# Small products moved between the attention units, cross attention two turns behind, more block buffers

### Which function is being tuned?

```python
def reference(x, ctx, mask, ...):             # x [64,128,128], ctx [64,120,128]
    x = x + xattn_L0(ctx, ctx, layernorm(x))  # one head of width 128
    x = x + ffn_L0(layernorm(x))              # self attention, 16 heads of width 8; q, k, v from
                                              # weights mixed per sequence out of the top 2 of 4 experts
    x = x + xattn_L1(layernorm(x), ctx, mask) # cross attention, 16 heads of width 8, 120 keys, mask
    x = x + ffn_L1(layernorm(x))              # each token: top 2 of 8 experts, gelu MLP, hidden 256
    return x

scores = einsum("bhqd,bhkd->bhqk", q, k) / sqrt(8)
out = softmax(scores) @ v
```

### What was edited?

The steps without units are gone. Each of 16 slots of a cycle now has, beside its unit, a first and a second small task, and nearly all of these use one PSUM bank (psA). A cycle holds groups at six depths: the self units of group t run in slots 8 to 15, their tails in the next cycle, and the cross units of group t - 2 in slots 0 to 7. In self units all eight exponents of a unit read PSUM with the row maximum as bias; before, VectorE subtracted the maximum for four heads and ScalarE took those four in one instruction. Keys are moved out of PSUM once by ScalarE, and GpSimd makes the four masked copies; queries of the self attention go to ScalarE. The expert blocks have five row buffers and four weight sets, and the hidden activations lie in the key buffer, which is free by then.

```diff
 SLOTS = 2 * UNITS
+ROWS = 5
+SETS = 4
+Groups = namedtuple("Groups", "t a x c d e")
 BANKS = 3
-TASKS = {"ctx": 0, "x": 1, "keys": 2, "vals": 3, "queries": 4, "scores": 5, "exps": 6, "turn": 7, "sum": 8,
-         "x1": 11, "gate": 13, "weigh": 14, "x3": 16, "route": 17}
-CUT = SLOTS + 8
-
-
-def unit(k, groups):
-
-    if 0 <= k < SLOTS:
-        w, n = 1 - k // UNITS, k % UNITS
-        if groups[w] is not None:
-            return w, n
+
+
+def unit(k, G):
+
+    if 0 <= k < UNITS and G.d is not None:
+        return 1, G.d, k
+    if UNITS <= k < SLOTS and G.c is not None:
+        return 0, G.c, k - UNITS
+    if -UNITS <= k < 0 and G.x is not None:
+        return 0, G.x, k + UNITS
     return None
...
+def ending(k, later, G):
+
+    for b in range(GROUP):
+        first = 2 * b + 5 + later
+        if G.d is not None and k == first:
+            return 1, G.d, b
+        if G.c is not None and k == UNITS + first:
+            return 0, G.c, b
+        if G.x is not None and k == UNITS + first - SLOTS:
+            return 0, G.x, b
     return None
...
-            iteration(1, 2, 1, 0, 3, 0, CUT)
-            with eng.Fori(2, NG - 2) as t:
-                iteration(t - 1, t, t - 1, t - 2, t + 1, CUT, STEPS)
-                iteration(t, t + 1, t, t - 1, t + 2, 0, CUT)
-            iteration(NG - 3, NG - 2, NG - 3, NG - 4, NG - 1, CUT, STEPS)
-            iteration(NG - 2, NG - 1, NG - 2, NG - 3, None)
...
+        def groups(t):
+
+            def only(g):
+                return g if not isinstance(g, int) or 0 <= g < NG else None
+
+            return Groups(t, only(t + 1), only(t - 1), only(t), only(t - 2), only(t - 3))
+
+        def cycles(eng, cycle):
+
+            for t in range(-1, 3):
+                cycle(groups(t))
+            with eng.Fori(3, NG - 1) as t:
+                cycle(Groups(t, t + 1, t - 1, t, t - 2, t - 3))
+            for t in range(NG - 1, NG + 3):
+                cycle(groups(t))
...
-        X = [sb(f"X{i}", [P, GROUP, P]) for i in range(5)]
+        X = [sb(f"X{i}", [P, GROUP, P]) for i in range(4)]
...
-        kb_b = sb("kb_b", [P, GROUP, 4])
+        kev = [sb(f"kev{i}", [P, GROUP, P]) for i in range(2)]
...
-        rw = [sb(f"rw{i}", [P, 2, WIDE]) for i in range(3)]
-        we = [[sb(f"we{i}{k}", [P, HID + FC * P + FC]) for k in range(2)] for i in range(3)]
+        rw = [sb(f"rw{i}", [P, 2, WIDE]) for i in range(ROWS)]
+        we = [[sb(f"we{i}{k}", [P, HID + FC * P + FC]) for k in range(2)] for i in range(SETS)]
...
-        hid = [[sb(f"hid{i}{k}", [P, FC, 2 * P]) for k in range(2)] for i in range(2)]
+        hid = [[km[0][:, 2 * i + k].rearrange("p (f u) t -> p f (u t)", f=FC) for k in range(2)] for i in range(2)]
...
@@ -477,13 +501,14 @@
             for i in range(BLOCKS):
                 row, high, low = (sp.value_load(tab_i[0:1, k, i:i + 1], min_val=0, max_val=most)
                                   for k, most in enumerate((DUMMY, E1 - 1, E1 - 1)))
-                if i >= 3:
-                    sp.wait_ge(by_p, 2 * (i - 2))
-                    sp.wait_ge(by_s, i - 2)
-                sp.dma_start(rw[i % 3][:], block_at(row)).then_inc(row_in[i % 3], 16)
+                if i >= ROWS:
+                    sp.wait_ge(by_s, i - ROWS + 1)
+                sp.dma_start(rw[i % ROWS][:], block_at(row)).then_inc(row_in[i % ROWS], 16)
+                if i >= SETS:
+                    sp.wait_ge(by_p, 2 * (i - SETS + 1))
                 for k, e in enumerate((high, low)):
-                    sp.dma_start(we[i % 3][k][:], d["experts"][bass.ds(e, 1), :, :]
-                                 .rearrange("o p c -> p (o c)")).then_inc(we_in[i % 3], 16)
+                    sp.dma_start(we[i % SETS][k][:], d["experts"][bass.ds(e, 1), :, :]
+                                 .rearrange("o p c -> p (o c)")).then_inc(we_in[i % SETS], 16)
...
+            def mask_keys(w, nk, done, ready, g, name, many):
+
+                for b in range(GROUP):
+                    gp.wait_ge(ready, at(g, name, b + 1 if many else 1))
+                    nc.gpsimd.tensor_tensor(
+                        km[w][:, b, :, 0:nk],
+                        kev[w][:, b, 0:nk].rearrange("p (o t) -> p o t", o=1).broadcast_to([P, 4, nk]),
+                        rmask[:].rearrange("p (r o) -> p r o", o=1).broadcast_to([P, 4, nk]),
+                        ALU.mult).then_inc(done, 1)
+
+            def cycle(G):
...
-                        gp.wait_ge(mzs, at(c, "mzs", 1))
+                    if c is not None and k == 7:
+                        mask_keys(0, TOK, k_s, ke_s, c, "ke_s", True)
...
+                    if k == 14:
+                        copies(x, c, a)
...
-            def probabilities(t, d_, w, n):
-
-                i = number(w, n)
+            def probabilities(w, g, n):
+
+                i = num(w, g, n)
                 nk = (TOK, KEYS)[w]
-                act.wait_ge(pt_p, at(t, "pt_p", i - 1))
-                act.wait_ge(sd_s, at(t, "sd_s", i + 1))
-                nc.scalar.activation(pr[i % 2][:, 0:4, 0:nk], sd[i % 2][:, :, 0:nk], ACT.Exp)
+                act.wait_ge(pt_p, nn(i - 1))
                 if w == 0:
-                    act.wait_ge(nm_s, at(t, "nm_s", 2 * i + 2))
+                    act.wait_ge(nm_s, 2 * i + 1)
+                    for r in range(4):
+                        h = n % 2 * HALF + r
+                        last = nc.scalar.activation(pr[n % 2][:, r, 0:nk],
+                                                    score_bank(w, n, 0)[:, r * nk:(r + 1) * nk],
+                                                    ACT.Exp, bias=nm[w][:, n // 2, h:h + 1])
+                    last.then_inc(sd_s, 1)
+                    act.wait_ge(nm_s, 2 * i + 2)
                 else:
-                    act.wait_ge(nf_s, at(d_, "nf_s", 2 * n + 2))
+                    act.wait_ge(sd_s, i + 1)
+                    nc.scalar.activation(pr[n % 2][:, 0:4, 0:nk], sd[n % 2][:, :, 0:nk], ACT.Exp)
+                    act.wait_ge(nf_s, at(g, "nf_s", 2 * n + 2))
                 for r in range(4):
                     h = n % 2 * HALF + 4 + r
-                    last = nc.scalar.activation(pr[i % 2][:, 4 + r, 0:nk],
+                    last = nc.scalar.activation(pr[n % 2][:, 4 + r, 0:nk],
                                                 score_bank(w, n, 1)[:, r * nk:(r + 1) * nk],
                                                 ACT.Exp, bias=nm[w][:, n // 2, h:h + 1])
                 last.then_inc(pr_s, 1)
...
+                if c is not None and k == 5:
+                    act.wait_ge(q_p, at(c, "q_p", 1))
+                    act.wait_ge(bc_s, at(c, "bc_s", 3))
+                    for b in range(GROUP):
+                        nc.scalar.activation(qg[0][:, b, :], psA[:, b * P:(b + 1) * P], ACT.Identity,
+                                             bias=bcs[:, b:b + 1], scale=float(DH) ** -0.5).then_inc(q_s, 1)
+                if c is not None and k == 6:
+                    act.wait_ge(k_p, at(c, "k_p", 1))
+                    for b in range(GROUP):
+                        nc.scalar.activation(kev[0][:, b, :], psA[:, b * P:(b + 1) * P], ACT.Identity,
+                                             bias=bc[:, b, 1:2]).then_inc(ke_s, 1)
...
-                        dve.wait_ge(pr_s, at(t, "pr_s", i - 1) if i else at(t, "pr_s", 0))
+                    if h == 0 and w == 1:
+                        dve.wait_ge(nf_s, at(g, "nf_s", 2 * n + 1))
+                        dve.wait_ge(pr_s, nn(i - 1))
 
                         nc.vector.tensor_tensor(
-                            sd[i % 2][:, :, 0:nk], src,
+                            sd[n % 2][:, :, 0:nk], src,
                             m.rearrange("p (h o) -> p h o", o=1).broadcast_to([P, 4, nk]),
                             ALU.add).then_inc(sd_s, 1)
                 if w == 1:
-                    dve.wait_ge(nf_s, at(d_, "nf_s", 2 * n + 2))
+                    dve.wait_ge(nf_s, at(g, "nf_s", 2 * n + 2))
                 if w == 1 and half == 1:
                     nc.vector.tensor_scalar(ew0[:, b, :], nm[w][:, b, :], MASKED, None, ALU.add).then_inc(ew_v, 1)
...
+            def cycle(G):
+                for k in range(SLOTS):
+                    now = unit(k, G)
+                    if now is not None:
+                        scores(*now)
+                    end = ending(k, 0, G)
                     if end is not None:
-                        heads_back(t, *end)
-                    end = ending(k, 1, groups)
+                        heads_back(*end)
+                    end = ending(k, 1, G)
                     if end is not None:
-                        pe.wait_ge(at_s, at(t, "at_s", batch(*end) + 1))
+                        pe.wait_ge(at_s, tail(*end) + 1)
                         nc.tensor.transpose(psX[:, 0:P], att[:].rearrange("p h c -> p (h c)"),
                                             ident[:]).then_inc(at_p, 1)
-                    now = unit(k - 2, groups)
```

(251 more changed lines are left out.)

676 lines of the change are left out of this document (303 added, 373 removed).

### What does the profiler show before the change?

How to read it: one execution, slowest core, us unless ns; L and a number is a source line. 1 busy time by engine, 2 the same in 40 slices (tenths; PEclk the granted TensorE clock), 3 DMA queues, 4 the chain that set the end, 5 groups by cost and what they waited for, 6 DMA issues and landing times. The chain is left out here.

```text
span 2464.3 us, 38506 instructions
## 1 busy us (share of the span) xinstructions
PE 1724.0 (70%) x11832; PEld 1157.8 (47%) x11832; DVE 1359.5 (55%) x3869; ACT 1144.2 (46%) x2895; POOL 541.9 (22%) x831
## 2 busy tenths in 40 slices
PE   3777769686786869687776968779835555555555
PEld 2444445354444545354544535445424555555555
DVE  3578677686867767686867768687621111111111
ACT  1565647474565647465564746557512222222221
POOL 2012130313213130321313031221211111111112
PEclk9788879697888869697887969788757777777777
DMA  1000000000000000000000000000033222222221
GB/s 54 9 9 10 18 18 5 17 5 17 9 14 19 7 17 5 17 5 17 9 17 17 5 17 5 13 9 10 9 117 110 86 87 86 87 88 86 86 78 65
DMA packets 65415, 83.59 MB, mean 34 GB/s; under 512 B 18282, under 2 KB 34982, under 8 KB 65280
## 3 DMA queue, kind: packets, MB, share of 16 engines
q1 hardware_dynamic: 58368, 69.41, 8.8%
q0 software_dynamic: 6912, 12.75, 1.5%
HBM read 61.67 MB, written 24.10 MB: 35 GB/s over the span
## 5 line engine op out<-in xcount | busy, mean ns | idle before, releaser
L1014 DVE TENSOR_REDUCE nm<-psS 128x4 f32<-128x480 f32 (+1 forms) x512 | 340.9, 666 | 188.8 <-PE psS L1181 187.7
L707 ACT ACTIVATE pt<-psT 128x1024 f32<-128x1024 f32 (+1 forms) x256 | 263.3, 1028 | 208.4 <-PE psT L1349 207.8
L1181 PE MATMUL psS<-km,qg 32*128 32x480 f32 (+1 forms) x1024 | 317.5, 699 | 27.2 <-DVE sd L1026 27.2
L723 ACT ACTIVATE pr<-psS,nm 128x120 f32<-128x120 f32 (+1 forms) x1024 | 289.1, 376 | 6.9 <-DVE nm L1018 6.6
L1349 PE MATMUL psT<-ident,pr 128*120 128x128 f32 (+1 forms) x2048 | 288.6, 287 | 0.0
L1349 PEld LDWEIGHTS psT<-ident,pr 128*120 128x120 f32 (+1 forms) x2048 | 244.5, 146 | 50.1 <-ACT pr L723 29.7
L529 POOL TENSOR_TENSOR ve<-mv,epst 128x1 f32<-128x1 f32 x128 | 29.7, 232 | 1017.3 <-DVE mv L877 1017.3
L641 POOL DMA_INDIRECT out_x<-res,where x120 | 116.5, 971 | 522.3 <-DVE res L1173 446.0
L716 ACT ACTIVATE pr<-sd 128x512 f32<-128x512 f32 (+1 forms) x256 | 158.3, 618 | 155.4 <-DVE sd L1026 155.4
L1181 PE MATMUL psS<-xt,we 128*128 128x256 f32 x480 | 196.6, 583 | 0.4 <-ACT hid L818 0.4
L1181 PE MATMUL psS<-mbig,identb 128*128 128x480 bf16 x256 | 90.0, 414 | 150.0 <-DVE sd L1026 147.4
(11 more groups left out here) (213 smaller groups left out, 3000.8 us busy)
## 6 DMA issues: line engine op xcount, KB each, us to landing
we<-in_experts SPq DMA_DIRECT2D x120, 257.0 KB, 3.1
rw<-sorted_rows SPq DMA_DIRECT2D x60, 260.0 KB, 2.6
sorted_rows<-empty SPq DMA_DIRECT2D x29, 260.0 KB, 2.3
X<-in_x SPq DMA_DIRECT2D x16, 256.0 KB, 2.7
ctx_in<-in_ctx SPq DMA_DIRECT2D x16, 240.0 KB, 2.8
msk_in<-in_mask SPq DMA_DIRECT2D x16, 240.0 KB, 2.6
out_x<-res,where POOLq DMA_INDIRECT x120, 3.3
sorted_rows<-RW,dest POOLq DMA_INDIRECT x64, 2.5
```

What stands on the lines that cost most here:

```text
L707: nc.scalar.activation(pt[i % 2][0:nk], psT[0:nk].rearrange("p a (h t) -> p (a h) t", t=P), ACT.Copy).then_inc(pt_s, 1)
L723: last = nc.scalar.activation(pr[i % 2][:, 4 + r, 0:nk], score_bank(w, n, 1)[:, r * nk:(r + 1) * nk], ACT.Exp, bias=nm[w][:, n // 2, h:h + 1])
L1014: nc.vector.tensor_reduce(m, src, AX_X, ALU.max, negate=True).then_inc(nm_s, 1)
L1181: return nc.tensor.matmul(out, lhsT, rhs, start=start, stop=stop, **kw)
```

### How fast was the old version?

| what | before |
|---|---|
| time, median of 3 | 2465.96 us (2465.86 to 2466.46) |
| time of the profiled execution, its span | 2466.06 us, 2464.3 us |
| mean granted TensorE clock | 0.796 |
| TensorE, busy share of the span | 70% |
| VectorE | 55% |
| ScalarE | 46% |
| GpSimd | 22% |
| start of the last group of score maxima | 1785 us |
| start of the first block's row load | 1857 us |

### What happened to the run time?

Change in run time: -17.6%.

| what | before | after |
|---|---|---|
| time, median | 2466.21 us (4 runs) | 2031.78 us (2026.28 to 2042.78, 4 runs) |
| ratio, 95% interval | | 0.8243 (0.8205 to 0.8281) |
| span of the profiled execution | 2464.3 us | 2024.5 us |
| start of the first block's row load | 1857.2 us | 1786.8 us |
| from there to the end | 607.1 us | 237.7 us |

The kernel is faster by 434 us, but 12 us above the top of the forecast's range. In the two profiles the gain of 439.8 us splits into 369.4 in the expert blocks (607.1 - 237.7) and 70.4 ahead of them.

A forecast was written before the change was run, and what follows sets the result against it. The prediction took attention turns, with TensorE fullest, and the 60 expert blocks, each waiting for its row load, to bound the kernel: 2466 - 267 (attention) - 300 (blocks), about 1900 us, range 1790 to 2020.

The forecast's parts named there:

- the load waited until VectorE was done with the old rows: Expert blocks: each block waits for its row load; five row buffers and four weight sets take load and VectorE off the path.
- 300 us forecast: Expert blocks: the gain from 60 blocks at 5.0 us less each.
- The size of a block: Expert blocks: one block estimated at 5.1 us instead of 10.1, from 6.1 of TensorE busy time and some clock back.
- The step that failed: Attention turns: small products go into the slots between units, so a full turn takes 90 us instead of 109.2.
- TensorE's 85 us of work: Attention turns: TensorE's busy time a turn, 0.777 x 109.2 us, with TensorE staying the limit.
- The term for the stops: Attention turns: some handovers of the one small bank, included in the 90 us a full turn beside 85 of work.
- 267 forecast: Attention part: 14 x 90 + 220 = 1480 us against 16 x 109.2 = 1747, a gain of 267.
- Partial cycles: Attention part: beside 14 full turns, cross units two turns behind leave about 220 us of partial ones.
- one subtraction less for VectorE and 4 us more a turn for ScalarE: Self units: four exponents at 1.13 us replace one at 0.62; key masks to GpSimd partly pay back; TensorE stays the limit.
- The way to a slower kernel: Small products hold TensorE's queue until ScalarE empties the single bank; slots over 8 us, loads not hidden: about 2490 us; slower 0.03.

### Why was the prediction right on the direction and wrong on the size?

**The main cause of the gain.** Of the 434 us, about 360 come from the additional row buffers in the expert blocks. With only these put back from five to three the kernel took 2389.6 us (one run) instead of 2031.8, and a block 9.8 us instead of 3.7. The forecast named this: the load waited until VectorE was done with the old rows, and the buffers take load and VectorE off the path. The term was too small, though: 300 us forecast, 369 measured between the two profiles. The size of a block was the error. I took 5.1 us, with a little of the clock given back; the trace shows 3.73, with TensorE, which no longer waits, at a granted clock of 1.00 (2.4 GHz) instead of 0.72 on average. The old chain hinted at it: eight products of the hidden layer took from 2.5 to 3.41 us there, 3.41 in 19 of 30 places; after the change the same eight take 1.73 on the chain. The mean clock alone would bring the 6.0 us of busy TensorE in an old block (118.2 of 200 us, times 10.1; the forecast put 6.1) to 4.3 (an estimate, 6.0 x 0.72); what the last 0.6 us is, no run took apart. Price the work at the clock of an engine without stops, not at the mean clock of one that waits. The Trainium skill, TensorE: Matmul & The Clock Gate, section Part 1: The HAM clock gate, has the throttled state as the default and activity as what releases it; the trace agrees, with 0.72 before and 1.00 after on the same products.

The other 70 to 80 us are the attention part, where the small products now run between the units: a full turn fell from 109.2 us to a cycle of 101.3. No run put this back alone.

**The step that failed.** The forecast had the small products fill the slots between units and a full turn fall from 109.2 to 90 us, with TensorE's 85 us of work, which leaves 5 us for handovers. A full cycle took 101.3 us. The work was about right (84.3 us a cycle; the old turn itself held 83.2, as the forecast's 85 came from a stretch of 120 us across two turns). The term for the stops was not: about 17 us a cycle in place of 5. Over 14 full cycles the missing 11.3 us are 158 us of the 197 by which the attention part fell short (267 forecast, 70 measured between the profiles). Partial cycles were forecast at about 220 us; the rest of the shortfall, about 40 us, lies in them and in taking sixteen whole turns for the time before, and no run took it apart.

**Two causes of the stops, each shown by a run.**

1. The self units' exponents from PSUM. The forecast counted them as one subtraction less for VectorE and 4 us more a turn for ScalarE, which had room, and went on. What counts is who sets the score bank free. With three banks in rotation the next unit's second score product needs the bank that holds this unit's first half. VectorE's maximum and subtraction leave it early; in the changed kernel it waits for ScalarE's turn in its program, behind the copy of transposed exponents, and TensorE stood 6.4 us a cycle there. With VectorE's subtraction put back and all else as changed the kernel took 1920.1 us, 112 less. With the subtraction back and about half of ScalarE's added time kept (four instructions from SBUF, 0.90 us, in place of one of 0.62) it took 1923.3: most of the price is the bank's release and not ScalarE's load. This part of the change is a loss, on which the forecast had no term.
2. VectorE's small tasks lie in a heap around the turn of the cycle: choice of experts and weight mixing in slots 15, 0 and 1. VectorE takes these in the order of its program, so the maxima and subtractions of the units behind it come late, and TensorE stood 3.3 and 2.0 us in slot 2. Of the 3.3 us about one is not in the heap: a minimum of 0.23 us takes 1.32 there, beside a GpSimd addition, and no run tested why. With two of the four mixings done two slots later the kernel took 1966.3 us, 66 less. VectorE's mean share (73% of the attention stretch) shows nothing of this.

With both edits the kernel took 1860.1 us, with 91.4 us a full cycle. That is near the forecast's 90, but not for the kernel as it was changed, and with other terms: 79.1 us of work at a higher clock and 12.3 of stops, not 85 and 5.

**Stops cost twice.** From the changed kernel to the one with both edits the cycle falls by 9.9 us. TensorE's busy share goes from 83.2% of 101.3 us (84.3) to 86.6% of 91.4 (79.1), so about half, 5.2 us, by this reckoning is the same work at a higher clock (0.85 to 0.91), and the rest is idle time. That the stops set the clock is read from the two together; no run changed one without the other. The forecast gave the attention turns no change of clock either way.

**What the forecast named and the trace did not bear out.** The way to a slower kernel was to be the single small bank, emptied late by ScalarE. TensorE waits for ScalarE on that bank only some 2 us a cycle; the longer waits on it, 2.4 and 1.6 us a cycle, end with VectorE.

**What stays open.** VectorE's 2.75 us without work at the turn of the cycle is put down to no other engine; that the loop's jump causes it was not tried.

### What carries over to other kernels?

Where banks rotate, ask which engine's instruction sets a bank free and when its turn comes in that engine's program; moving a read of the bank from VectorE, 83% busy with it, to ScalarE, 62% busy, cost 112 us here, since it moved the release. When small tasks go into slots between units, count per slot and per in-order engine what stands ahead of the instruction that others wait for, not the sum over a cycle. When a wait leaves TensorE's path, price what remains at the clock of an unbroken stretch: blocks fell from 10 to 3.7 us, where TensorE's busy time at the old clock was near 6 (59% of 10.1).

### What did the runs show of the hardware that was not expected?

- In the changed kernel slow products stood behind a stop of TensorE of under a microsecond. After 0.78 us of waiting for the self exponents, the eight transposes took 1.66 us instead of 1.04, at a granted clock of 0.58. That this stop alone lowered the clock is not shown:

```profile
1005.92 1.13 PE L1227 MATMUL psS<-km,qg 32*128 32x512 f32 x4 [0.78 <-ACT pr L762]
...
1007.14 1.66 PE L1470 MATMUL psT<-ident,pr 128*128 128x128 f32 x8
```

```profile
1007.14:1008.80 1.66, 1.66 (x10) 1.66 (x10) 1.56 (x7) 0.37 (x1) 0.00 (x0) 0.58 0.00 0
```

- Four exponents of 128 columns take 1.13 us from PSUM, with the row maximum as bias, and 0.90 from SBUF without it, where one instruction of 512 from SBUF takes 0.62. In the Trainium skill, Perfetto Trace Analysis, section DVE / Act Engine Instruction, there is a fixed cost per instruction that weighs most on small operands; the rows from SBUF agree, 0.90 us for four against 0.62 for one.
- From 1800 to 1900 us, with 237 GB/s and the DMA engines 80% busy, row loads took 2.9 us in the median and 4.6 at most (2.6 in the median before), and with five buffers TensorE was still busy 99.95 of 100 us.
